# Row maxima and exponentials over pairs of PSUM banks in a decoder layer with differential attention

## The chip, the cores and the metric

The kernel runs on the 8 cores of one Trainium2 chip, every core with the same program. Each core computes the attention part for all 32 batches (it needs batch statistics over all of them) and the feed-forward part for its own 4. The metric is the time in microseconds (us) of the slowest core; the median of 3 runs is 401.18 us (400.92 to 403.31).

## What is computed

```python
# x: 32 batches x 128 rows x 128; ctx: 32 x 120 x 128; 16 heads, each with two maps of depth 4
q, k, v = split(x @ w_qkv.T)
def sdpa(qi, ki): return softmax(qi @ ki.T * scale) @ v          # 128 x 128 scores for each of 32 maps
o = rms_norm(sdpa(q1, k1) - lam * sdpa(q2, k2)) * w              # per head
x = layernorm(x + o @ w_proj.T + b_proj)
x = layernorm(x + softmax(x @ ctx.T) @ ctx)                      # cross attention
xn = batchnorm(x) over all 32 batches                            # needs all of them
x = layernorm(x + product-key top-8 feed-forward of xn)          # own 4 batches
```

## The kernel before

**Stage 1** treats the 32 batches in a software pipeline of `STEPS` steps `i`, each cut into 8 slots `c`. An operation of batch `b` stands in a given slot of step `i = b + lag`; every engine has its own instruction queue with that order written out, and semaphores (`s1[...]`) tie the queues together. `LAST1` (12) is the number of steps from a batch's first operation to its last, so there are 44 steps. The engines are TensorE (PE), VectorE (DVE), ScalarE (ACT), GpSimd (POOL) and the DMA queue of SyncE (SP).

**The scores.** Each batch has 32 maps, 4 (`MC`) to a slot `k`. They are computed twice. The S stream (line 1212) has the query rows on the partitions: four matmuls of 32 rows by 128 columns fill one PSUM bank of 512 columns, and DVE takes the row maxima of it (line 802, `nmax`). The maxima are split in two bf16 parts (POOL, lines 458 and 460), turned (PE, 1252), copied (ACT, `nmT`) and written by DMA (SP, 396) into spare rows of `q4`, so that the ST stream (line 1218), which computes the transposed scores, has them subtracted already. ACT takes the exponential of each bank of ST (line 610, `p32`). `stream(start, i, c)` says which batch and which of its 8 slots a stream is at, from the slot at which it starts (`AT_S` 18, `AT_MAX` 19, `AT_ST` 35, `AT_EXP` 36). The slot `k` also fixes which quarter of the PE array's rows is used: `map_rows(k)` is rows 32·(k % 4) to 32·(k % 4)+31. With 18 and 35, S and ST are at neighbouring slots and so in different quarters.

**Banks.** S alternates between banks 4 and 5 (`s_bank[k % 2]`), ST between 6 and 7. PE may write slot `k` once the reader of slot `k-2` is done: `s_max` and `exp_ok` up to `k - 1`.

**The rest of a step on PE**: the product with v (`weigh`, line 1161, 8 matmuls to a call; two calls in slot 0 and two in slot 4), the turn of that result (`turn_back`, 1173), the qkv product of the newest batch (1243), the output projection (1274), cross-attention scores (1283) and product (1237), and transposes of the maxima, of `on`, `x1`, `p2` and `x2` (1252, 1256, 1259, 1265, 1268). DVE evacuates and normalises: `rs` and `oa` (785, 790), `od` (857), `oss`, `y1`, `st1`, `mv1`, `nmax2`, `y2`, `st2`, `mv2`, `xstats`, `qk_rest`. ACT makes the copies from PSUM (all at line 556, by a helper), `lnv`, `guess` and `p2`. `keep_busy` (1084) and line 1207 issue matmuls on zeros.

**The end of stage 1.** `fold_keys` (1133) and `own_products` (1144) prepare the feed-forward between the last steps, at `FOLD_AT` and `OWN_AT`; ACT evacuates the latter through Gelu (595), after a load of another table (680). When all 32 `xstats` are there, line 891 aggregates them; stage 2 follows and is not touched.

## Time and profile before

| | |
|---|---|
| time, median of 3 runs | 401.18 us |
| the profiled execution's own time, and its span on the slowest core (core 7) | 404.11 us, 401.8 us |
| spans of the 8 cores | 393.6 to 401.8 us |
| PE busy (matmul) | 331.4 us, 82% |
| DVE busy | 333.8 us, 83% |
| ACT busy | 266.0 us, 66% |
| POOL busy | 206.0 us, 51% |
| row maxima, line 802 | 256 instructions, 171.7 us |
| exponentials, line 610 | 256 instructions, 148.7 us |

The first row is what the kernel is judged by; the second is one execution, on which all rows below rest. Busy times overlap between engines. PE's granted clock is a share of full speed, 2.4 GHz.

### The profile page before, as it was taken

The numbers are of one execution on the slowest core, as the hardware profiler recorded it, in microseconds if no ns is written. First come the engines' busy times: TensorE is split into PE (matmuls) and PEld (weight loads), VectorE is DVE, ScalarE is ACT, GpSimd is POOL, SyncE is SP. The second block draws the span as 40 slices with busy tenths as digits, with TensorE's granted clock in tenths as the row PEclk, the third lists the DMA queues.
The fourth block names the chain that finished last, engine by engine and source line by source line (L and its number), as shares of the span: only waits on it lengthen the run. The fifth ranks groups of instructions, "written<-read, shape, count | busy, mean of one in ns | idle before, by whom it ended". The sixth has DMA issues, their size and how long they took to land.

```text
span 401.8 us, 13418 instructions; the slowest of 8 cores (393.6 to 401.8 us)
## 1 busy us (share of the span) xinstructions
PE 331.4 (82%) x4815; PEld 207.1 (52%) x4815; DVE 333.8 (83%) x1123; ACT 266.0 (66%) x761; POOL 206.0 (51%) x593
## 2 busy tenths in 40 slices
PE   8699999999999999999999999999988720035664
PEld 3344545556555565555555655565676500034564
DVE  5278878999999999999999999996555599998593
ACT  3425879899988998899889998888622541014220
POOL 1112245566777678767777677867752210652200
PEclk9899989999999999999999999999957875555856
DMA  2984954565679745654564447610000300000000
GB/s 67 195 138 91 130 109 81 119 110 113 96 127 95 124 88 116 123 111 88 108 124 107 93 99 120 69 29 3 2 2 0 105 0 1 0 4 5 2 10 22
DMA packets 91817, 30.38 MB, mean 76 GB/s; under 512 B 76008, under 2 KB 91368, under 8 KB 91624
## 3 DMA queue, kind: packets, MB, share of 16 engines
q1 hardware_dynamic: 91608, 29.45, 39.9%
q8 instruction: 40, 0.66, 0.7%
q14 instruction: 25, 0.20, 0.2%
q10 hardware_dynamic: 144, 0.07, 0.1%
HBM read 11.94 MB, written 0.26 MB: 30 GB/s over the span
## 4 chain that ended last, share of the span: by engine, by line
PE 54%; ACT 14%; DVE 12%; issue 12%; POOL 4%; DMA 2%; SPq 1%; POOLq 0%; DVEq 0%; ACTq 0%
PE psum L1212 14%; PE psum L1161 9%; ACT qk_parts L556 6%; ACT p L610 5%; PE psum L1243 5%; PE psum L1173 4%; PE psum L1218 3%; PE psum L1274 3%; PE psum L1237 2%; PE psum L1084 2%; DVE nmax L802 2%; PE psum L1330 2%; DMA bias_t<-in_L_attn_b_proj 2%; PE psum L1256 2%; DVE top L920 1%
## 5 line engine op out<-in xcount | busy, mean ns | idle before, releaser
L802 DVE TENSOR_REDUCE nmax<-psum 128x4 f32<-128x512 f32 x256 | 171.7, 676 | 10.2 <-PE psum L1212 8.9
L610 ACT ACTIVATE p<-psum 128x512 f32<-128x512 f32 x256 | 148.7, 615 | 16.1 <-PE psum L1218 15.3
L1212 PE MATMUL psum<-k,q 32*128 32x128 bf16 x1024 | 91.2, 215 | 8.5 <-ACT p L610 4.7
L1218 PE MATMUL psum<-q,k 32*128 32x128 bf16 x1024 | 94.3, 217 | 0.6 <-ACT p L610 0.5
L1212 PEld LDWEIGHTS psum<-k,q 32*128 32x128 bf16 x1024 | 55.6, 92 | 71.1 <-issue 34.7
L1161 PE MATMUL psum<-p,vp 128*32 128x256 f32 x1024 | 69.5, 389 | 0.2 <-ACT p L610 0.2
L1218 PEld LDWEIGHTS psum<-q,k 32*128 32x128 bf16 x1024 | 56.4, 93 | 3.6 <-ACT p L610 2.0
L481 POOL TENSOR_TENSOR qk_parts<-qk_rest,qk_parts 128x128 bf16<-128x128 f32 x32 | 14.6, 455 | 68.3 <-ACT qk_parts L556 68.3
L556 ACT ACTIVATE qk_parts<-psum 128x384 bf16<-128x384 f32 x64 | 27.9, 489 | 24.7 <-PE psum L1243 24.5
L1161 PEld LDWEIGHTS psum<-p,vp 128*32 128x32 f32 x1024 | 26.8, 109 | 18.4 <-ACT p L610 0.8
L1243 PE MATMUL psum<-w_qkv,xT_all 128*128 128x384 f32 x64 | 27.9, 518 | 0.0
L556 ACT ACTIVATE qk_parts<-qk_rest 128x256 bf16<-128x256 f32 x64 | 24.4, 461 | 3.8 <-DVE qk_rest L840 3.8
L1330 PE MATMUL psum<-yhi,xhot 64*64 64x16 f16 x384 | 10.6, 194 | 18.8 <-POOL ylo L268 12.5
L1084 PE MATMUL psum<-idle 128*128 128x512 bf16 (+1 forms) x76 | 22.1, 408 | 1.3 <-POOL idle L428 1.3
L873 DVE BATCH_NORM_STATS2 xstats<-psum 128x6 f32<-128x128 f32 x32 | 9.5, 297 | 16.4 <-ACT p2T L556 14.5
L556 ACT ACTIVATE pv_s<-psum 128x512 f32<-128x512 f32 x32 | 20.4, 638 | 2.3 <-PE psum L1161 2.3
L524 POOL TENSOR_TENSOR cand<-top 128x512 f32<-128x512 f32 x2 | 8.9, 4456 | 24.3 <-DVE top L920 24.3
L1173 PE MATMUL psum<-ident_p,pv_s 128*128 128x128 f32 x128 | 21.0, 286 | 0.1
L1330 PEld LDWEIGHTS psum<-yhi,xhot 64*64 64x64 f16 x384 | 9.9, 141 | 19.5 <-issue 19.4
L556 ACT ACTIVATE wsb<-psum 64x512 f32<-64x512 f32 x12 | 7.5, 627 | 17.5 <-PE psum L1330 14.2
L475 POOL TENSOR_TENSOR rstd<-ve,neg_half 128x1 f32<-128x1 f32 x32 | 17.7, 552 | 0.0
L499 POOL TENSOR_TENSOR rstd<-ve,neg_half 128x1 f32<-128x1 f32 x32 | 17.6, 551 | 0.0
(180 smaller groups left out, 738.8 us busy)
## 6 DMA issues: line engine op xcount, KB each, us to landing
xT_all<-in_xT SPq DMA_DIRECT2D x8, 256.0 KB, 3.7
x_all<-in_x SPq DMA_DIRECT2D x8, 256.0 KB, 3.8
cT_all<-in_ctxT SPq DMA_DIRECT2D x8, 240.0 KB, 3.7
c_all<-in_ctx SPq DMA_DIRECT2D x8, 240.0 KB, 3.6
wq_s<-in_L_ffn_w_q SPq DMA_DIRECT2D x16, 64.0 KB, 2.5
iota_t<-const_iota SPq DMA_DIRECT2D x1, 1024.0 KB, 4.8
gel<-in_L_ffn_key_in SPq DMA_DIRECT2D x4, 128.0 KB, 7.0
k<-qk_parts SPq DMA_TRANSPOSE x32, 3.3
```

Source lines behind the costliest of these rows:

```text
L475: nc.gpsimd.tensor_tensor(rstd1[:, :], ve1[:, :], neg_half[:, 0:1], ALU.pow).then_inc(s1["rstd1_ok"], 1)
L499: nc.gpsimd.tensor_tensor(rstd2[:, :], ve2[:, :], neg_half[:, 0:1], ALU.pow).then_inc(s1["rstd2_ok"], 1)
L556: copy = lambda o, i: nc.scalar.activation(o, i, ACT.Copy)
L610: nc.scalar.activation(p32[:, k, :], st_bank[k % 2][:, :], ACT.Exp, scale=SCALE).then_inc(s1["exp_ok"], 1)
L802: nc.vector.tensor_reduce(nmax[b % 2][:, MC * k:MC * k + MC], s_bank[k % 2][:, :].rearrange("q (g k) -> q g k", g=MC), AX.X, ALU.max, nega ...
L1084: mm(bank[1][:, 0:n], idle[:, 0:128], idle[:, 0:n], start=True, stop=True)
L1161: last = mm(pv_bank[VW * g:VW * g + VW, 2 * T * (n // 2):2 * T * (n // 2) + 2 * T], values[:, at:at + VW], p32[:, 2 * n:2 * n + 2, T * g:T ...
L1173: last = nc.tensor.transpose(turned_at(m), pv_s[:, m, :], ident_p[:, :])
L1212: last_s = mm(s_bank[at % 2][:, cols], q4[scored % DEEP][rows, slot, :], k4[scored % DEEP][rows, slot, :], start=True, stop=True)
L1218: last_st = mm(st_bank[k % 2][:, cols], k4[b % DEEP][rows, slot, :], q4[b % DEEP][rows, slot, :], start=True, stop=True)
L1243: mm(qkv_ps, xT_all[b // CHUNK % RING][:, b % CHUNK, :], w_qkv[:, :], start=True, stop=True).then_inc(s1["qkv_ps"], 1)
L1330: last = mm(o, xhot[p][CA * a:CA * a + CA, t // 2, :, t % 2], y[p][CA * a:CA * a + CA, t // 2, :, t % 2], start=(n == 0), stop=(n == 1))
```

## The change

Both streams are laid out in pairs of slots. PE writes slots `k` (even) and `k+1` into the two banks of a stream; then one `tensor_reduce` reads banks 4 and 5 together (1024 columns, 8 maxima a row) and one exponential reads banks 6 and 7 together (1024 columns). PE waits once for each pair, at the even slot, until the reader of the whole pair before is done (`s_max` and `exp_ok` up to `k`). Both streams start on even slots, 14 and 30, 16 apart, so that they are at the same `k`.

All other work of a step moves to odd slots with new lags; in slot 1 PE does the maxima's transpose, `turn_back` and qkv, in slot 3 one `weigh` and three transposes, in slot 5 one `weigh`, the x2 transpose, projection, `s2` and `pv2`, in slot 7 two `weigh`. DVE does `rs`, `oa`, `od` back to back in slot 1. On ACT `lnv` and `guess` stand together in slot 5. The pipeline is 3 steps shorter (`LAST1` 9). PSUM banks 0 to 2 are shared out anew, the second homes for `s2` and `pv2` in the last steps go. q and k are handed to their transposing DMAs one by one. The matmuls on zeros stand differently. `fold_keys`, `own_products` and the Gelu come 2 to 3 steps earlier. The diff, cut to its core; the rest of it moves the same operations to the slots and lags named here:

```diff
-        LAST1 = 12
-        LATE = B + 6
+        LAST1 = 9
+        LATE = B + 2
         STEPS = B + LAST1
-        AT_S, AT_MAX, AT_ST, AT_EXP = 18, 19, 35, 36
+        AT_S, AT_MAX, AT_ST, AT_EXP = 14, 14, 30, 30
...
-        qkv_ps, p2T_ps, x2T_ps = bank[0][:, 0:384], bank[0][0:S, 0:128], bank[0][:, 128:256]
+        qkv_ps, s2_ps, pv2_ps = bank[0][:, 0:384], bank[0][:, 0:S], bank[0][:, 128:256]
-        nmT_ps, proj_ps, s2_ps = bank[2][0:2 * MAPS, 384:512], bank[2][:, 128:256], bank[2][:, 256:256 + S]
-        oT_ps, x1T_ps, pv2_ps = bank[2][:, 0:128], bank[2][:, 128:256], bank[2][:, 256:384]
+        proj_ps, x2T_ps = bank[1][:, 0:128], bank[1][:, 128:256]
+        oT_ps, x1T_ps, p2T_ps, nmT_ps = bank[2][:, 0:128], bank[2][:, 128:256], bank[2][0:S, 256:384], bank[2][0:2 * MAPS, 384:512]
-        s2_of = lambda b: s2_ps if b + 9 < LATE else bank[1][:, 0:S]
-        pv2_of = lambda b: pv2_ps if b + 11 < LATE else pv_bank[:, 0:128]
...
-        X1_LATE, X2_LATE = LATE - 2 - 8, LATE - 2 - 11
+        X1_LATE, X2_LATE = LATE - 7, LATE - 9
...
-                    sp.wait_ge(s1["lo_ok"], b + 1)
+                    sp.wait_ge(s1["lo_ok"], 2 * b + 1)
                     wait(sp, s1["st_ps"], SLOTS * (b - DEEP + 1))
+                    turned(q4[b % DEEP][:, :, :], 0, b, qT_in)
+                    sp.wait_ge(s1["lo_ok"], 2 * b + 2)
                     turned(k4[b % DEEP][:, :, :], 1, b, kT_in)
-                    turned(q4[b % DEEP][:, :, :], 0, b, qT_in)
...
-                    if live(b):
+                    if live(b) and k % 2 == 1:
                         act.wait_ge(s1["st_ps"], upto(b, SLOTS, k + 1))
-                        nc.scalar.activation(p32[:, k, :], st_bank[k % 2][:, :], ACT.Exp, scale=SCALE).then_inc(s1["exp_ok"], 1)
+                        nc.scalar.activation(p32[:, k - 1:k + 1, :], psum[:, 6:8, :], ACT.Exp, scale=SCALE).then_inc(s1["exp_ok"], 2)
...
+                    b = i - 5
+                    if c == 5 and live(b):
+                        act.wait_ge(s1["oss_ok"], b + 1)
+                        nc.scalar.activation(lnv[:, :], oss[:, :], ACT.Ln, scale=DOWN).then_inc(s1["lnv_ok"], 1)
+                        act.wait_ge(s1["lnv_ok"], b + 1)
+                        nc.scalar.activation(guess[:, :], lnv[:, :], ACT.Exp, scale=-0.5).then_inc(s1["guess_ok"], 1)
+                    if c == 7 and live(i - 4):
+                        weighted_values(i - 4)
...
+                if i == B + 4:
+                    folded_keys()
                 if i == B + 6:
-                    folded_keys()
-                if i == B + 9:
                     nc.scalar.preload_act_table_set("gelu_and_others")
                     gelu(0)
-                if i == B + 11:
+                if i == B + 8:
                     gelu(1)
...
-                    if live(b):
+                    if live(b) and k % 2 == 1:
                         dve.wait_ge(s1["s_ps"], upto(b, SLOTS, k + 1))
-                        nc.vector.tensor_reduce(nmax[b % 2][:, MC * k:MC * k + MC],
-                                                s_bank[k % 2][:, :].rearrange("q (g k) -> q g k", g=MC), AX.X, ALU.max,
-                                                negate=True).then_inc(s1["s_max"], 1)
-                    if c == 1 and live(i - 6):
-                        head_values(i - 6)
+                        nc.vector.tensor_reduce(nmax[b % 2][:, MC * (k - 1):MC * k + MC],
+                                                psum[:, 4:6, :].rearrange("q s (g k) -> q (s g) k", g=MC), AX.X, ALU.max,
+                                                negate=True).then_inc(s1["s_max"], 2)
+                    b = i - 5
+                    if c == 1 and live(b):
+                        head_sums(b)
+                        head_values(b)
+                        dve.wait_ge(s1["oa_ok"], b + 1)
+                        a = oa[b % 2][:, :, :, :].rearrange("p (b s) g e -> p s b (g e)", s=2)
+                        nc.vector.scalar_tensor_tensor(od[b % 2][:, :, :], a[:, 1], neg_lam[:, :],
+                                                       a[:, 0], ALU.mult, ALU.add).then_inc(s1["od_ok"], 1)
...
+                at = SLOTS * i + c
                 if i == 0 and c >= 3:
                     keep_busy(512, 512, 512)
-                if i == 1 and c >= 3:
+                if i == 1 and 3 <= c < 6:
                     keep_busy(512)
-                if i == 2 and c >= 2 or i == 3 or i == 4 and c < 3:
-                    keep_busy(512, 256)
-                if i == 4 and c >= 3:
-                    keep_busy(512)
-                if i == 2 and c == SLOTS - 1:
+                if AT_S <= at < AT_ST and c % 2 == 1:
+                    keep_busy(512, 256, 512, 256)
+                if at == AT_S + 5:
                     keep_busy(512, 512, 512, 512, 512)
+                if AT_ST <= at < 5 * SLOTS and c % 2 == 1:
+                    keep_busy(512, 512)
...
+                if n == 0:
+                    wait(pe, s1["pvs_ok"], b)
...
-            FOLD_AT = {B + 4: [0], B + 5: [1]}
-            OWN_AT = {B + 7: [(0, 0), (0, 1)], B + 8: [(0, 2), (0, 3)], B + 10: [(1, 0), (1, 1)],
-                      B + 11: [(1, 2), (1, 3)]}
+            FOLD_AT = {B + 2: [0], B + 3: [1]}
+            OWN_AT = {B + 5: [(0, 0), (0, 1)], B + 6: [(0, 2), (0, 3)], B + 7: [(1, 0), (1, 1)],
+                      B + 8: [(1, 2), (1, 3)]}
+            WEIGH_AT = {3: (0,), 5: (1,), 7: (2, 3)}
...
-                        wait(pe, s1["s_max"], upto(b, SLOTS, k - 1))
+                        if k % 2 == 0:
+                            wait(pe, s1["s_max"], upto(b, SLOTS, k))
...
-                        wait(pe, s1["exp_ok"], upto(b, SLOTS, k - 1))
-
-                    if i == 5 and c in (1, 3, 5, 6, 7) or i == 6 and c in (1, 3, 6):
-                        mm(st_bank[k % 2][:, 0:256], idle[:, 0:128], idle[:, 0:256], start=True, stop=True)
+                        if k % 2 == 0:
+                            wait(pe, s1["exp_ok"], upto(b, SLOTS, k))
+
+                    if live(b) and i in (5, 6, 7, 8) and c % 2 == 0:
+                        n = 512 if i < 7 else 256
+                        mm(st_bank[k % 2][:, 0:n], idle[:, 0:128], idle[:, 0:n], start=True, stop=True)
...
-                    if c in (0, 4) and live(i - 5):
-                        weigh(i - 5, c // 2)
-                        weigh(i - 5, c // 2 + 1)
...
+                    b = i - 3
+                    if c == 1 and live(b):
...
+                        mm(nmT_ps, nm_parts[:, :, :, :].rearrange("q g p k -> q (g p k)"), ident_h[:, :], start=True,
+                           stop=True).then_inc(s1["nmT_ps"], 1)
+                    b = i - 5
+                    if c == 1 and live(b):
...
+                        turn_back(b)
+                    b = i
+                    if c == 1 and live(b):
...
+                        mm(qkv_ps, xT_all[b // CHUNK % RING][:, b % CHUNK, :], w_qkv[:, :], start=True, stop=True).then_inc(s1["qkv_ps"], 1)
+                    if live(i - 4):
+                        for n in WEIGH_AT.get(c, ()):
+                            weigh(i - 4, n)
```

## Rows read from the trace of the kernel before

**Rows 1.** The page: its first line.
```profile
span 401.8 us, 13418 instructions; the slowest of 8 cores (393.6 to 401.8 us)
```
**Rows 2.** Stretches: us, then busy time (x count) of PE, PEld, DVE, ACT, POOL, then clock, DMA, GB/s.
```profile
220.00:240.00 20.00, 19.19 (x273) 11.65 (x263) 18.77 (x56) 18.44 (x57) 14.38 (x46) 1.00 0.43 93
```
**Rows 3.** Groups by line and shape, 100 to 260 us: busy us, mean ns of one.
```profile
L802 DVE TENSOR_REDUCE nmax<-psum 128x4 f32<-128x512 f32 x157 | 105.7, 673 | 0.1
L610 ACT ACTIVATE p<-psum 128x512 f32<-128x512 f32 x158 | 92.3, 619 | 6.7 <-PE psum L1218 6.6
...
L790 DVE TENSOR_TENSOR oa<-psum,rs 128x256 f32<-128x256 f32 x20 | 8.3, 414 | 0.0
...
L857 DVE SCALAR_TENSOR_TENSOR od<-oa,neg_lam 128x128 f32<-128x128 f32 x20 | 6.8, 341 | 0.0
L785 DVE RECIPROCAL rs<-psum 128x32 f32<-128x32 f32 x20 | 6.8, 340 | 0.0
...
L819 DVE TENSOR_REDUCE nmax<-psum 128x1 f32<-128x120 f32 x20 | 5.5, 273 | 0.0
```
**Rows 4.** The chain that ended last, in order of time: start us, us, what.
```profile
60.86 0.14 issue
```
**Rows 5.** Timeline of a steady step and the next: start us, us, engine, line, operation.
```profile
152.33 0.49 PE L1237 MATMUL psum<-c_all,p2T 120*128 120x128 f32 x2
152.65 0.81 PE L1243 MATMUL psum<-w_qkv,xT_all 128*128 128x384 f32 x2
153.40 0.23 PE L1212 MATMUL psum<-k,q 32*128 32x128 bf16 x1
...
155.52 0.23 PE L1252 MATMUL psum<-ident_h,nm_parts 128*64 128x128 bf16 x1
...
156.27 0.22 PE L1212 MATMUL psum<-k,q 32*128 32x128 bf16 x1
...
160.78 0.81 PE L1243 MATMUL psum<-w_qkv,xT_all 128*128 128x384 f32 x2
```
**Rows 6.** Timeline around one slot, both streams live.
```profile
266.23 0.23 PE L1212 MATMUL psum<-k,q 32*128 32x128 bf16 x1
266.24 0.22 PE L1218 MATMUL psum<-q,k 32*128 32x128 bf16 x1
...
266.27 0.67 DVE L802 TENSOR_REDUCE nmax<-psum 128x4 f32<-128x512 f32 x1
266.30 0.21 PE L1212 MATMUL psum<-k,q 32*128 32x128 bf16 x1
...
267.00 0.23 PE L1212 MATMUL psum<-k,q 32*128 32x128 bf16 x1 [0.38 <-DVE nmax L802]
...
268.25 1.27 DVE L802 TENSOR_REDUCE nmax<-psum 128x4 f32<-128x512 f32 x2
```
**Rows 7.** Timeline of PE where only the ST stream is left.
```profile
283.76 0.66 PE L1173 MATMUL psum<-ident_p,pv_s 128*128 128x128 f32 x4
284.25 0.39 PE L1274 MATMUL psum<-w_pt,oT 128*128 128x128 f32 x2
...
284.79 0.39 PE L1218 MATMUL psum<-q,k 32*128 32x128 bf16 x4
285.11 1.07 PE L1161 MATMUL psum<-p,vp 128*32 128x256 f32 x16
...
286.11 0.41 PE L1218 MATMUL psum<-q,k 32*128 32x128 bf16 x8
```
**Rows 8.** Timeline of the end of stage 1: last exponentials, fold, first Gelus, aggregate.
```profile
286.54 1.09 ACT L610 ACTIVATE p<-psum 128x512 f32<-128x512 f32 x2 [0.39 <-PE psum L1218]
...
295.04 3.48 PE L1133 MATMUL psum<-keys_t,wq_s 128*128 128x32 f32 x16
...
312.45 2.07 ACT L595 ACTIVATE gel<-psum 128x512 f32<-128x512 f32 x4
...
317.26 1.02 DVE L891 BATCH_NORM_AGGREGATE bmv<-xstats 128x2 f32<-128x192 f32 x1
```
**Rows 9.** The two streams by source line: ns min/median/max, first and last start us.
```profile
L1212 PE MATMUL psum<-k,q x1024: 211/214/309, 18.5 to 272.6; 32*128 32x128 bf16 x171
...
L1218 PE MATMUL psum<-q,k x1024: 211/214/309, 34.8 to 286.3; 32*128 32x128 bf16 x171
```

More of the change, by code:

```diff
@@ L666, in _ @@
[L666 to L671 removed]
+                            copy(v[:, n, :, at, :], qk_rest[b % 2][:, n, :, :].unsqueeze(2).to_broadcast(
+                                [T, MAPS, 2, HD])).then_inc(s1["mid_ok"], 1)
@@ new lines, in _ @@
+                    b = i - 7
+                    if c == 7 and live(b):
+                        act.wait_ge(s1["nmax2_ok"], b + 1)
+                        wait(act, s1["y2_ok"], upto(i - 8))
+                        nc.scalar.activation(p2[:, :], s2_ps, ACT.Exp, bias=nmax2[:, :],
+                                             accum_out=sum2[:, :]).then_inc(s1["p2_ok"], 1)
+                    b = i - 9
+                    if c == 7 and 0 <= b < OWN:
+                        act.wait_ge(s1["xst_ok"], b + 1)
+                        copy(x2t_own[:, b, :], x2T_ps).then_inc(s1["x2T_ok"], 1)
@@ L810, in _ @@
+                    b = i - 6
+                    if c == 5 and live(b):
                         dve.wait_ge(s1["proj_ps"], b + 1)
-                        wait(dve, s1["s2_ps"], upto(i - 10))
                         if first_of_chunk(b):
@@ new lines, in _ @@
+                    b = i - 9
+                    if c == 5 and live(b):
+                        wait_norm(pe, 2, b + 1)
+                        nc.tensor.transpose(x2T_ps, x2_of(b), ident[:, :]).then_inc(s1["x2T_ps"], 1)
+                    b = i - 6
+                    if c == 5 and live(b):
+                        pe.wait_ge(s1["oT_ok"], b + 1)
+                        mm(proj_ps, oT[:, :], w_pt[:, :], start=True, stop=True).then_inc(s1["proj_ps"], 1)
+                    if c == 5 and (live(i - 7) or live(i - 8)):
+                        wait(pe, s1["rest_ok"], upto(i))
+                        wait(pe, s1["y2_ok"], upto(i - 9))
+                        wait(pe, s1["p2_ok"], upto(i - 8))
@@ L1269, in _ @@
[L1269 to L1283 removed]
+                        mm(pv2_ps, p2T[:, :], c_all[b // CHUNK % RING][:, b % CHUNK, :], start=True, stop=True).then_inc(s1["pv2_ps"], 1)
```

350 lines of the change are left out of this document (150 added, 200 removed).

## The prediction, made before the changed kernel was run

> **What bounds the kernel now.** I began with the page for the span [rows 1] and went to the table of stretches, since the shares are means over stages that differ. In a steady stretch of 20 us PE is busy 19.19, DVE 18.77 and ACT 18.44, at full granted clock [rows 2]: three engines close to full, so no single one can be called the bound, and a saving on one of them is worth only what the others let through. Then the timeline for the period: the qkv product starts at 152.65 and again at 160.78, a step of 8.13 us [rows 5], 1.02 us a slot. From the groups, eight row maxima cost DVE 8 x 0.67 and eight exponentials cost ACT 8 x 0.62 in a step [rows 3], the two largest items on these engines.
>
> The second thing to see is the double buffering. At 266.27 DVE still reads one bank while PE has begun at 266.23 to fill the other; the slot at 267.00 starts 0.06 after the maximum of 266.27 ends at 266.94, and the view names that maximum as what released it [rows 6]. The reading of one bank lies beside the writing of the next. A chain of write, read, write exists, but it has two slots (2.04 us) to close.
>
> Last, the frame: the S stream runs from 18.5, ST from 34.8 [rows 9], the last exponentials end at 286.54 + 1.09 = 287.6, stage 1 ends with the aggregate at 317.26 [rows 8], and 84.5 us of stage 2 follow, which the change leaves alone.
>
> **What it removes.** Half of the maxima and exponentials as instructions. Two maxima of 512 columns in a row take 1.27 us [rows 6], which bounds one of 1024 from above; from below, the maximum over 120 columns takes 0.273 and over 512 0.673 [rows 3], 1.02 ns a column, so 0.673 + 512 x 1.02 ns = 1.20. I take 1.20, as it is the same operation with one start less. Two exponentials in a row take 1.09 [rows 8]; one cannot be under the 0.62 of 512 columns and should save a start as DVE's does (0.07), so I take 1.05 and keep 0.9 to 1.25 (twice 0.62) for the range; for DVE the top of the range is 1.35, twice 0.673. Gain in busy time: 4 x 0.07 us a step on DVE, 4 x 0.04 on ACT.
>
> **What it adds: a closed chain.** With one reader for both banks and one wait for both, PE cannot write anything of a stream while its reader works. Four matmuls of one quarter start 0.06 apart (266.23 to 266.30; four take 0.39 with the last one's 0.21) [rows 6, 7]. S and ST are now at the same `k`, so a slot's eight go through the same quarter: the last starts 7 x 0.06 = 0.42 after the first, the last of S 0.36. The odd slot uses the next quarter, and I take it to run beside the even one: at 286.11 eight matmuls of two adjacent slots, in two quarters, took 0.41 together, where a lone slot's four took 0.39 [rows 7]; one after the other they would need 0.18 + 0.06 + 0.39 = 0.63. The readers start 0.25 after the last matmul starts (it starts at 286.31, the exponential at 286.54) [rows 7, 8]. PE resumes 0.06 after a maximum [rows 6] and 0.14 after an exponential, the piece of the chain that is called issue [rows 4]. So a pair takes at least:
>
> DVE side 0.36 + 0.25 + 1.20 + 0.06 = 1.87 us; ACT side 0.42 + 0.25 + 1.05 + 0.14 = 1.86 us.
>
> Four pairs: 7.5 us, already most of the 8.13.
>
> A rule of the Trainium skill speaks against this. The trace shows two quarters' matmuls interleaved, 0.41 for eight [rows 7]. The page "PSUM — Partial Sum Buffer", section "Engine vs sequencer instructions", says that matmuls start and complete in program order; by it the odd slot's eight would follow the even slot's eight, and its time is the first rival below.
>
> **The step, pair by pair.** Other PE work starts 0.14 after the last start (284.79 + 0.18 to 285.11) [rows 7], so at 0.42 + 0.14 = 0.56.
> - Slots 0 and 1: maxima's transpose 0.16 (estimate: a fifth of the five small ones in 155.52 to 156.27), `turn_back` 0.49 (283.76 to 284.25), qkv 0.75 (152.65 to 153.40) [rows 5, 7]: 1.96, above the 1.87.
> - Slots 2 and 3: PE needs 0.56 + one `weigh` 0.50 (half of 285.11 to 286.11) + 0.4. But in slot 1 DVE does `rs`, `oa`, `od` one after another, each waiting for the one before. Its maximum hands over at 0.36 + 0.25 + 1.13; then 0.34 + 0.41 + 0.26 [rows 3] and two waits of about 0.05: free at 2.85. The next maximum could begin at 1.96 + 0.61 = 2.57. It is 0.28 late, and PE waits for it: 2.15.
> - Slots 4 and 5: 0.56 + 0.50 + transpose 0.15 + projection and `s2` 0.54 (284.25 to 284.79) + `pv2` 0.32 (152.33 to 152.65) + 0.08 to turn round [rows 5, 7]: 2.15, PE's own.
> - Slots 6 and 7: two `weigh`, 1.56 with the start; 1.87 stands.
>
> Sum 8.13 us. ACT's work between two exponentials (qkv copies in slot 1, `lnv` after `guess`, `pv_s` and `p2` in slot 7) fits to about 0.1 us, so I write 8.2: against 8.13, nothing gained. What DVE and ACT save by half the starts is spent by the engine that waits for PE to refill.
>
> **Queues that the moved work passes.** POOL is busy 14.38 of 20 us [rows 2], so about 5.9 of a step; its order is new, but each product is due a pair or more after it is ready. On SP the maxima's DMA now has slots 1 to 6 (4.4 us), before it had slot 6 to the next 3 (5 us); the two transposing DMAs follow it and are due a step later. I cost both queues at nothing. If a DMA of maxima came late, the whole pair and both readers would stand still.
>
> **Beginning, ramp and end.** S starts when the keys are turned, as before (18.5). A pair of S alone takes 0.18 + 0.25 + 1.20 + 0.06 = 1.7; eight pairs and the long filler make 14.3, so ST starts at 32.8, 2.0 earlier. ST then needs: its first pair 1.9, step 4 7.5, steps 5 and 6 8.8 each (a 512-column filler before each even slot, about 0.3 with the turn-round, is now in the closed chain), steps 7 and 8 8.45, 23 steps of 8.2, step 32 8.0, step 33 7.8, step 34 8.5 (fold in it), the rest 5.2. That is 261.6 us. Before it was 287.6 - 34.8 = 252.8, since its early steps took 7 to 8. Loss 8.8. From the last exponential to the aggregate it was 317.3 - 287.6 = 29.7 us, seven steps; now five. The bare chain of the last batch (weigh, turn, norm, projection, norm, cross attention, norm) adds up to some 16 to 17 us by the durations of these operations; to that come the second fold (1.9 at full clock, 3.48 at half [rows 8]), own products and a table load with four Gelus (2.07 [rows 8]) that now stand ahead of the last `p2T` copy. I take 22.7, gain 7.0. Stage 2 unchanged.
>
> **Sum.** -2.0 + 8.8 - 7.0 = -0.2 us on a span of 401.8. The profiled execution's own time was 404.11, 2.3 above its span; the same difference is put on the median of 401.18: **401 us**.
>
> **Rivals.**
> - *The two quarters do not overlap* (slower; chance 0.2). Eight and eight in sequence lengthen every write by about 8 x 0.06 = 0.45. The pair becomes 2.3, slots 4 and 5 2.6, the step about 9.5, over some 29 steps +38: **440 us**. For it: here sixteen instructions would have to be passed, in the row only eight. Against it: rows 7. It decides from the point where the odd slot starts more than 0.1 late; half of it gives 420.
> - *The chain closes later than I take it* (slower; 0.2). A maximum of 1.35 and an exponential of 1.25 make the pair 2.0 to 2.06 in the three pairs that the chain sets, +0.45 a step: **414 us**.
> - *Shorter than summed* (faster; 0.22). The step is 7.85 because DVE's three operations cost less wait and ACT's exponential is at 0.95, and the last five steps take 20: 23 x -0.35 and -2.7 give **390 us**. For it: PE's own need in the new order is only 0.56 x 4 + 5 = 7.2.
> - *No change that matters*, as summed (0.38): 394 to 409 by itself.
>
> **Chances.** About 1% (4 us) is what a measurement of this kernel can tell from no change. The summed case lies mostly within it, with tails to both sides. Faster by over 1%: 0.24. Within: 0.34. Slower: 0.42. The range must hold the second and third rival and half of the first: 388 to 422; a strict order of all matmuls lies outside.
>
> **What would show it.** Right: a period of the qkv product of 8.0 to 8.4; sixteen matmuls whose starts span 0.4 to 0.5 at each even slot; a maximum of 1.2 and an exponential near 1.05; PE idle before even slots, released by the maximum after slots 1 and 3; S idle gaps on DVE where before there were none; 22 to 24 us from the last exponential to line 891. Wrong: starts that span 0.85 (first rival), a maximum above 1.3, a wait on the maxima's DMA, a clock below full in the steady steps because PE pauses in each pair, or a period outside 7.9 to 8.5.

## The result, and the profile after

The changed kernel takes 453.69 us (median of 4 runs, 451.41 to 455.83) against 402.25 us of the kernel before in the same runs (400.92 to 403.79): a ratio of 1.128, 95% interval 1.119 to 1.136. The forecast was 401, with 388 to 422 as its range. It is slower than every rival too; the first, 440 us, stood outside the range already. Executions in which the cores of one die ran longer and at a lower clock than those of the other are left out of all ratios and intervals; of e3_one_bank_readers and e12_before_one_quarter that leaves one execution each, 415.8 and 602.5 us, and the profiles of e3_one_bank_readers and e4_fillers show executions that are left out.

The page of the profiled execution; its own time was 455.34, its slowest core is core 2:

```profile
span 453.4 us, 13327 instructions; the slowest of 8 cores (442.1 to 453.4 us)
...
PE   7688989999999999998999999998998763005764
...
PEclk9696665799999999999999999997579588555558
```

Against [rows 1] that is 51.6 us more of span. In stage 1 the clock row (a slice is 11.3 us) has two wide dents that the ramp and the end of the streams fall into: four slices of 6, 6, 6 and 5 from 34 to 79 us, and 7, 5, 7 from 306 to 340 us.

The same stretch as [rows 2], then four others of core 2, then the last of them on core 7 (us, busy time with count of PE, PEld, DVE, ACT, POOL, clock, DMA, GB/s):

```profile
220.00:240.00 20.00, 18.67 (x254) 11.89 (x253) 17.89 (x41) 17.15 (x41) 12.91 (x42) 1.00 0.52 104
```
```profile
40.00:60.00 20.00, 18.23 (x162) 8.89 (x162) 9.32 (x13) 9.78 (x18) 2.90 (x6) 0.66 0.26 58
60.00:80.00 20.00, 18.27 (x148) 10.65 (x153) 8.75 (x14) 9.79 (x21) 6.39 (x23) 0.51 0.32 58
80.00:100.00 20.00, 18.62 (x221) 11.79 (x223) 14.01 (x27) 13.64 (x32) 6.66 (x22) 0.90 0.33 64
310.00:330.00 20.00, 19.60 (x181) 12.65 (x185) 12.44 (x28) 9.14 (x22) 9.55 (x30) 0.57 0.09 22
```
```profile
310.00:330.00 20.00, 17.48 (x248) 10.83 (x246) 14.63 (x44) 15.03 (x34) 11.03 (x37) 1.00 0.06 13
```

In the steady part the clock is full, but all three busy engines are less busy than before: DVE 17.89 for 18.77, ACT 17.15 for 18.44. In the ramp the clock is at its lower level, 1.2 GHz, for some 40 us. There PE counts as busy for 18 of 20 us while its readers are half idle (DVE 9.32 and 8.75).

The groups that answer to [rows 3], 100 to 260 us, and the waits of the same stretch:

```profile
L794 DVE TENSOR_REDUCE nmax<-psum 128x8 f32<-128x1024 f32 x72 | 88.1, 1223 | 16.1 <-PE psum L1201 15.5
L607 ACT ACTIVATE p<-psum 128x1024 f32<-128x1024 f32 x72 | 73.8, 1025 | 21.0 <-PE psum L1207 20.2 <-issue 0.3
```
```profile
PEld psum L1201 <- DVE nmax L794: 35.0, 54, 1.2
ACT p L607 <- PE psum L1207: 20.2, 49, 0.8
DVE nmax L794 <- PE psum L1201: 15.5, 40, 0.5
```

A maximum of 1.22 us and an exponential of 1.03: the forecast's 1.20 and 1.05. But before both, the reader sits idle for PE (15.5 and 20.2 us), and PE's weight loads wait for the reader (35.0 us). The exponential's idle time in [rows 3] was 6.7, the maximum's 0.1. Now the timeline of PE at one steady pair (L1201 is S, L1207 is ST, L1153 is `weigh`), and of another pair the first and the last start of S on PE, then the maximum on DVE (two fences):

```profile
202.10 0.22 PE L1201 MATMUL psum<-k,q 32*128 32x128 bf16 x1
202.16 0.21 PE L1207 MATMUL psum<-q,k 32*128 32x128 bf16 x1
202.22 0.21 PE L1201 MATMUL psum<-k,q 32*128 32x128 bf16 x1
202.28 0.21 PE L1207 MATMUL psum<-q,k 32*128 32x128 bf16 x1
202.33 0.23 PE L1201 MATMUL psum<-k,q 32*128 32x128 bf16 x2
202.39 0.23 PE L1207 MATMUL psum<-q,k 32*128 32x128 bf16 x2
202.44 0.23 PE L1201 MATMUL psum<-k,q 32*128 32x128 bf16 x2
202.50 0.23 PE L1207 MATMUL psum<-q,k 32*128 32x128 bf16 x2
202.57 0.21 PE L1201 MATMUL psum<-k,q 32*128 32x128 bf16 x1
...
202.74 0.21 PE L1207 MATMUL psum<-q,k 32*128 32x128 bf16 x1
202.88 0.64 PE L1153 MATMUL psum<-p,vp 128*32 128x256 f32 x8
```
```profile
209.35 0.23 PE L1201 MATMUL psum<-k,q 32*128 32x128 bf16 x1 [0.68 <-DVE nmax L794]
...
209.94 0.21 PE L1201 MATMUL psum<-k,q 32*128 32x128 bf16 x1
```
```profile
209.67 0.17 DVE L873 BATCH_NORM_AGGREGATE mv<-st 128x2 f32<-128x6 f32 x1
210.26 1.22 DVE L794 TENSOR_REDUCE nmax<-psum 128x8 f32<-128x1024 f32 x1 [0.42 <-PE psum L1201]
211.40 0.35 DVE L779 RECIPROCAL rs<-psum 128x32 f32<-128x32 f32 x1
```

Sixteen starts span 0.64 us (202.10 to 202.74), neither the 0.42 of the forecast nor the 0.85 or so of its first rival. Four starts come alone, then eight in twos (from 0.23 to 0.42), then four alone: the odd slot's matmuls begin when four of the even slot's eight are still to come. The Trainium skill's page "PSUM — Partial Sum Buffer", section "Engine vs sequencer instructions", has all matmuls start in program order; by these rows the next quarter's do pass, but not all of the eight, and the measurement decides here. The pairs begun at 209.35, 211.55, 213.79 and 216.12 take 2.20, 2.24, 2.33 and 2.18 us, 8.95 in all.

**The account on core 2.** ST starts at 35.5 (forecast 32.8), its last exponential ends at 345.6, the aggregate starts at 371.7. From ST's start to the last exponential that is 310.2 where the forecast had 261.6. It splits at the qkv products (first and last starts of each stretch):

| part | forecast | measured | difference |
|---|---|---|---|
| ST starts | 32.8 | 35.5 | +2.7 |
| ramp, fifth to eleventh qkv (39.2 to 111.3) | 50.2 | 72.1 | +21.9 |
| steady, to the 32nd (300.4) | 172.2 | 189.1 | +16.9 |
| the rest of ST's 261.6 | 39.2 | 48.9 | +9.7 |
| last exponential to aggregate | 22.7 | 26.1 | +3.4 |
| stage 2 | 84.5 | 81.6 | -2.9 |

The forecast for the ramp is the sum of its own steps (7.5 + 2 x 8.8 + 2 x 8.45 + 8.2 = 50.2), for the steady part 21 x 8.2. Together +51.7, the whole miss of the span. (261.6 is the total that the forecast states; its own terms add up to 262.0.) Two things were to be explained: a steady step of 9.0 for 8.2, and a clock that the forecast had taken as full.

### The profile page after: what moved, and what is told of

Read it like the earlier page. It is cut to its first block, busy times and chain, and to the rows that moved or that the text cites. A ratio compares the mean times of both kernels' runs of the same rounds, so it can differ in the third digit from the quotient of the medians.

```text
span 453.4 us, 13327 instructions; the slowest of 8 cores (442.1 to 453.4 us)
## 1 busy us (share of the span) xinstructions
PE 363.4 (80%) x4816; PEld 236.2 (52%) x4824; DVE 336.8 (74%) x996; ACT 272.7 (60%) x633; POOL 204.0 (45%) x592
## 4 chain that ended last, share of the span: by engine, by line
DVE 40%; PE 38%; issue 9%; ACT 4%; DMA 4%; POOL 2%; SPq 2%; DVEq 0%; POOLq 0%; ACTq 0%
DVE nmax L794 21%; PE psum L1201 10%; PE psum L1153 7%; PE psum L1207 7%; DVE oa L784 2%; DVE topi L918 2%; DMA bias_t<-in_L_attn_b_proj 2%; PE psum L1233 2%; PE psum L1284 2%; PE psum L1266 2%; PE psum L1073 2%; PE psum L1261 2%; DMA q<-nmT 2%; DVE rs L779 1%; PE psum L1277 1%
## 5 line engine op out<-in xcount | busy, mean ns | idle before, releaser
L794 DVE TENSOR_REDUCE nmax<-psum 128x8 f32<-128x1024 f32 x128 | 156.6, 1224 | 61.2 <-PE psum L1201 60.3
L607 ACT ACTIVATE p<-psum 128x1024 f32<-128x1024 f32 x128 | 131.2, 1025 | 63.4 <-PE psum L1207 62.6
L1201 PE MATMUL psum<-k,q 32*128 32x128 bf16 x1024 | 106.9, 226 | 23.9 <-DVE nmax L794 19.7
L1201 PEld LDWEIGHTS psum<-k,q 32*128 32x128 bf16 x1024 | 75.7, 97 | 69.1 <-DVE nmax L794 54.5
L1207 PE MATMUL psum<-q,k 32*128 32x128 bf16 x1024 | 106.9, 226 | 1.5 <-ACT p L607 1.0
L1153 PE MATMUL psum<-p,vp 128*32 128x256 f32 x1024 | 82.6, 421 | 0.0
L1207 PEld LDWEIGHTS psum<-q,k 32*128 32x128 bf16 x1024 | 77.2, 98 | 3.7 <-ACT p L607 2.9
L468 POOL CAST nm_parts<-nmax 128x32 bf16<-128x32 f32 x32 | 6.7, 211 | 96.9 <-DVE nmax L794 96.9
L477 POOL TENSOR_TENSOR qk_parts<-qk_rest,qk_parts 128x128 bf16<-128x128 f32 x64 | 27.8, 455 | 15.9 <-ACT qk_parts L553 15.9
L1153 PEld LDWEIGHTS psum<-p,vp 128*32 128x32 f32 x1024 | 24.6, 114 | 18.0 <-issue 4.7
L1331 PE MATMUL psum<-yhi,xhot 64*64 64x16 f16 x384 | 11.3, 199 | 17.5 <-POOL ylo L268 12.5
L447 POOL TENSOR_TENSOR osq<-od 128x128 f32<-128x128 f32 x32 | 12.9, 403 | 26.0 <-DVE od L809 25.9
```

The costliest lines, as they stand in the source:

```text
L477: nc.gpsimd.tensor_tensor(v[:, n, :, at, :], qk_rest[b % 2][:, n, :, :], v[:, n, :, MID_AT, :], ALU.subtract).then_inc(s1["lo_ok"], 1)
L607: nc.scalar.activation(p32[:, k - 1:k + 1, :], psum[:, 6:8, :], ACT.Exp, scale=SCALE).then_inc(s1["exp_ok"], 2)
L794: nc.vector.tensor_reduce(nmax[b % 2][:, MC * (k - 1):MC * k + MC], psum[:, 4:6, :].rearrange("q s (g k) -> q (s g) k", g=MC), AX.X, ALU.m ...
L1153: last = mm(pv_bank[VW * g:VW * g + VW, 2 * T * (n // 2):2 * T * (n // 2) + 2 * T], values[:, at:at + VW], p32[:, 2 * n:2 * n + 2, T * g:T ...
L1201: last_s = mm(s_bank[at % 2][:, cols], q4[scored % DEEP][rows, slot, :], k4[scored % DEEP][rows, slot, :], start=True, stop=True)
L1207: last_st = mm(st_bank[k % 2][:, cols], k4[b % DEEP][rows, slot, :], q4[b % DEEP][rows, slot, :], start=True, stop=True)
```

## The experiments

The first column of numbers is the median time, with its ratio to the kernel before on the same chip and the interval. "Step" is the mean of the 17 periods from the thirteenth qkv product to the thirtieth, "ramp" the time from the fifth to the eleventh, both on the slowest core of the profiled execution (in brackets the shortest ramp of any core). The kernels ran on several chips, on which the kernel before took 401.8 to 404.7 us, so between kernels a difference of 2 us is not told by the times alone.

| kernel | time, ratio | step | ramp |
|---|---|---|---|
| before | 402 | 8.17 | 45.9 (44.4) |
| after | 453.7, 1.128 (1.119 to 1.136) | 9.01 | 72.1 (66.0) |
| e1_interleaved | 426.7, 1.056 (1.050 to 1.062) | 8.59 | 58.5 (55.0) |
| e2_quarters | 421.8, 1.041 (1.035 to 1.048) | 8.30 | 54.2 (52.7) |
| e3_one_bank_readers | 415.8, 1.027 (one execution; all four 415.8 to 522.6) | 8.32 | 65.1 (50.6) |
| e4_fillers | 454.2, 1.125 (1.117 to 1.132) | 8.98 | 72.9 (60.2) |
| e6_one_bank_quarters | 405.1, 1.007 (1.002 to 1.012) | 8.24 | 46.3 (46.3) |
| e7_od_later | 419.4, 1.045 (1.040 to 1.050) | 8.27 | 53.2 (52.2) |
| e8_pairs_in_before | 417.3, 1.040 (1.034 to 1.045) | 8.52 | 50.1 (50.1) |
| e9_no_chain_fillers | 416.4, 1.034 (1.030 to 1.038) | 8.15 | 49.7 (48.7) |
| e10_interleaved_fillers | 427.1, 1.065 (1.059 to 1.071) | 8.53 | 59.9 (56.6) |
| e11_one_bank_13 | 410.0, 1.019 (1.012 to 1.026) | 8.26 | 51.2 (46.2) |
| e12_before_one_quarter | 602.5 (one execution; all four 602.5 to 606.6) | 14.94 | 79.7 (48.5) |
| e13_turned_order | 415.5, 1.034 (1.028 to 1.041) | 8.34 | 56.0 (52.3) |
| e14_turned_order_best | 409.2, 1.021 (1.016 to 1.026) | 8.37 | 50.1 (48.2) |
| e15_before_turned | 402.9, 1.002 (0.999 to 1.005) | 8.12 | 44.1 (44.1) |

Theory A: a pair takes long to write because S and ST go through the same quarter. Theory B: the order and the quarters don't matter, the closed chain does.

### The order within a pair

```diff
-                            rows, slot = map_rows(at), MC * (at // MC) + s
...
+                        for d in range(2 if c % 2 == 0 else 0):
...
+                                rows, slot = map_rows(at + d), MC * ((at + d) // MC) + s
...
+                                rows, slot = map_rows(k + d), MC * ((k + d) // MC) + s
```

> The changed kernel, with the sixteen matmuls of a pair all issued at the even slot and the two slots alternating, so that neighbours in program order go to different quarters of TensorE. Theory A (the write of a pair is long because a slot's eight matmuls of one quarter stand in a row, and the other quarter's can pass only some of them): the sixteen starts span about 0.42 us instead of 0.64, the period of the qkv product falls from 8.95 to about 8.2, and the time by about 15 to 18 us, to about 437. Theory B (the order of the matmuls does not matter; the closed chain of write, read and hand-over does): span and period stay at 0.64 and 8.95, and the time stays at 454.

One pair of it on PE (L1202 is S, L1208 is ST):

```profile
207.76 0.23 PE L1202 MATMUL psum<-k,q 32*128 32x128 bf16 x2 [0.57 <-DVE nmax L794]
207.82 0.22 PE L1208 MATMUL psum<-q,k 32*128 32x128 bf16 x2
...
208.16 0.22 PE L1208 MATMUL psum<-q,k 32*128 32x128 bf16 x2
208.31 0.42 PE L1153 MATMUL psum<-p,vp 128*32 128x256 f32 x4
```

All sixteen in twos, 0.41 from first to last: the number that the forecast had assumed for program order as it was. The pairs from 205.52 on take 2.24, 2.19, 2.02 and 2.04 us, 8.49 for 8.95. Theory B falls. Theory A's starts came as expected, its step of 8.2 did not: 8.59 over seventeen periods. The gain of 27 us is more than the 15 to 18 expected: 14 of it lie in the ramp.

### The quarters

```diff
-        AT_S, AT_MAX, AT_ST, AT_EXP = 14, 14, 30, 30
+        AT_S, AT_MAX, AT_ST, AT_EXP = 12, 12, 30, 30
```

> The changed kernel with the S stream and its maxima two slots earlier (12 instead of 14), so that at one even slot S and ST go through different quarters of TensorE: a pair then uses all four, each for four matmuls. Theory A (the quarters set how long a pair takes to write): the starts of the sixteen span 0.2 to 0.45 us, the period falls from 8.95 to between 7.8 and 8.3, and the time to 430 to 438. Theory B (the closed chain alone): nothing changes but the stream of S that begins 2 us earlier, 452 to 455.

The starts now span 0.21 and the step is at the upper edge of what theory A expected; the time, 421.8, is 8 us below it. The clean form of the same edit came later: nothing moved in time, only ST's slots taken in another order.

```diff
-                            rows, slot = map_rows(k), MC * (k // MC) + s
+                            rows, slot = map_rows(k ^ 2), MC * (k // MC) + s
...
+                n = n ^ 1
```

(The exponential writes `p32` at `k ^ 2` too, and the first and last product of a sum in `weigh` go by the old `n`.)

> The changed kernel with nothing moved in time: only the order in which ST goes through its slots is turned (2, 3, 0, 1, 6, 7, 4, 5), so that at one even slot S and ST use different quarters of TensorE. Theory A (the collision of the quarters is the failing step): starts of the sixteen within 0.2 to 0.25 us, period 8.2 to 8.4 as in e2_quarters, ST still starts at 32 to 35, so the time is 3 to 6 us below that of e2_quarters, 415 to 419. If the gain of e2_quarters came from the two slots of lead of S instead, the period stays at 8.95 and the time at 450.

415.5: **38.2 of the 53 us that were missed hang on which quarter ST goes through.** The forecast's step of 8.2 is then met, in part by luck: ST starts at 30.8 to 33.3 (forecast 32.8), and on core 0 the ramp takes 53.3 (forecast 50.2) and the step 8.18, but the sixteen starts span 0.21 there, where the forecast had 0.42. The steps of the eight cores lie between 8.18 and 8.38. The slowest two, 2 and 3, showed a granted clock of 0.81 from 10 to 171 us, but cores 6 and 7, at 1.00 in the steps, had 8.36 and 8.34 too, so the clock does not explain these.

### Readers of one bank

```diff
-                        if k % 2 == 0:
-                            wait(pe, s1["s_max"], upto(b, SLOTS, k))
+                        wait(pe, s1["s_max"], upto(b, SLOTS, k - 1))
...
+                                                s_bank[k % 2][:, :].rearrange("q (g k) -> q g k", g=MC), AX.X, ALU.max,
```

(and the same for the exponential and its wait)

> The changed kernel with its new layout kept, but one maximum and one exponential of 512 columns for each slot and PE waiting for the reader of the slot before the last, as the kernel before does: the chain has two slots to close again. If the closed chain of the pairs is what lengthens the steady step (theories A and B both say so), the period returns to 8.1 to 8.3 and the ramp to steps of 8 to 9 us at full granted clock, and the time is 400 to 412. Rival C (the relayout itself costs: S and ST in one quarter, the other work moved): the period stays above 8.7 and the time above 435.

> The kernel with one-bank readers in the new layout (e3_one_bank_readers, step 8.24 us in the steady part), and in addition the S stream two slots earlier, so that S and ST go through different quarters as in e2_quarters. It fills the table of two by two: closed chain and one quarter 8.95, closed chain and different quarters 8.29, two slots to close and one quarter 8.24. Theory A (the collision of the quarters costs time only because the readers wait for the whole pair): here it buys nothing, the step is 8.15 to 8.3 and the sixteen matmuls in a row still shorten to about 0.2 us. Rival (the collision costs PE time of its own, about 0.4 us in each pair, whatever the readers do): the step falls well below 8.0.

The step of the first is as expected (most single steps 8.25), its ramp is not: on seven of eight cores of the profiled execution the clock lay at 0.50 for 14 to 34 us, and in another execution one core took 520.3 us at a mean clock of 0.663, where the other seven took 411.5 to 426.5. With the quarters parted as well, no core's clock leaves 1.00 between 28 and 104 us, the ramp is 46.3 and the time 405.1, 1.007 of the kernel before: the new layout alone, without the merged readers, costs little. The table of steps is as theory A has it: closed chain and one quarter 9.0, either one undone 8.3, both 8.2. The collision costs the steady step something only because a reader waits for the whole pair. But 11 us of time went with it (415.8 to 405.1; by the ratios 8) in a kernel whose step did not care, and this is what the theory had no place for. The 11 rest on one execution of e3_one_bank_readers.

### The merged readers alone

The kernel before, its own placement, with the pair's readers and waits; the sixteen matmuls are issued at the even slot, ST starts a slot later, and the fillers in ST's banks stand in even slots too:

```diff
-        AT_S, AT_MAX, AT_ST, AT_EXP = 18, 19, 35, 36
+        AT_S, AT_MAX, AT_ST, AT_EXP = 18, 18, 36, 36
```

> The kernel before with the merged readers alone: its own placement of all other work, one maximum and one exponential for each pair of banks, the sixteen matmuls of a pair issued together at the even slot, S at 18 and ST at 36 so that a pair uses all four quarters. It tells the merged readers from the relayout. Theory A (with four quarters the pair's own chain is 0.2 + 0.25 + 1.2 + 0.06 = about 1.75 us and hides beside PE's 2 us of work): step 8.1 to 8.6, time 402 to 418. Rival (a closed chain always costs, since all of an engine's other work must lie between its readers): step above 8.7, time above 425.

417.3 with a step of 8.52, inside theory A's numbers: in this placement the merged readers with their waits cost 15 us, without a collision. One pair of four takes 2.61 (on core 1, the rows below). In it PE waits for DVE's `qk_rest`, which stands behind a maximum of 1.21 (L802; `p`'s transpose is L1268):

```profile
206.36 0.42 DVE L840 TENSOR_TENSOR qk_rest<-psum,qk_parts 128x256 f32<-128x256 f32 x1
```
```profile
206.84 0.33 PE L1268 MATMUL psum<-ident,p 128*120 128x128 f32 x1 [0.30 <-DVE qk_rest L840]
...
207.54 0.66 PE L1173 MATMUL psum<-ident_p,pv_s 128*128 128x128 f32 x4
```

### The clock

```diff
-                    keep_busy(512, 256, 512, 256)
+                    keep_busy(*[512] * 6)
...
-                    keep_busy(512, 512)
+                    keep_busy(*[512] * 5)
```

> The changed kernel with more filler matmuls between slots: 6 x 512 columns instead of 512, 256, 512, 256 in the odd slots in which S runs alone, and 5 x 512 instead of 2 x 512 in the odd slots of the first step or so of ST. Theory D (the long steps of the ramp, 14.9, 12.7, 14.7 and 10.7 us, are work at the lower granted clock that PE's pauses bring on): the granted clock stays at 1.00 from 34 to 60 us, the steps fall to about 9 to 10.5, and the time falls by 10 to 16 us, to about 438 to 444. Rival (the ramp is long by its waits, the low clock is only what follows): the steps stay within 1 us of those of the changed kernel and the time stays at 452 to 456.

By the time the rival holds, by the cores theory D does in part. Five cores ran the ramp at 1.00, in 60.2 us each, against 66.0 to 72.1 in the changed kernel. Cores 4 and 6 fell to 0.50 from about 56 us on for some 37 us, took 73 and set the end. Within one execution, with the same instructions, the lower clock cost 13 us of ramp. The time did not move because it is the slowest core's: in the execution of 454.2 us too, core 6 took 452.1 at a mean clock of 0.864, the others 437.7 to 443.6 at 0.89 to 0.90.

The collision alone, in the kernel before, is one slot's difference:

```diff
-        AT_S, AT_MAX, AT_ST, AT_EXP = 18, 19, 35, 36
+        AT_S, AT_MAX, AT_ST, AT_EXP = 18, 19, 34, 35
```

> The kernel before with ST and its exponentials one slot earlier (34 and 35 instead of 35 and 36), nothing else: S and ST then go through the same quarter of TensorE in every slot, eight matmuls in a row of one quarter instead of four and four. It puts the collision alone into the kernel with two banks to go on with. Theory A (a longer write costs nothing while the reader works on the other bank): step 8.1 to 8.25, time 401 to 405. Rival (the collision costs PE's own time in every layout, 0.2 us in each of eight slots): step 9 or more, time above 425.

602.5 us. The number is within the rival's (step 9 or more, above 425), its mechanism is not what happened: where the clock held, the step is 8.37, not 9, and the rest is clock, which neither theory had. Core 0 at the fall and later, then the same late stretch on core 2:

```profile
34.00:36.00 2.00, 1.95 (x15) 1.03 (x13) 0.85 (x2) 1.58 (x5) 0.41 (x2) 1.00 1.01 184
36.00:38.00 2.00, 2.00 (x20) 1.18 (x19) 1.82 (x4) 1.52 (x4) 0.00 (x0) 1.00 0.43 121
38.00:40.00 2.00, 2.00 (x18) 1.31 (x17) 1.02 (x2) 1.48 (x5) 0.86 (x2) 0.67 0.00 0
```
```profile
200.00:220.00 20.00, 20.00 (x153) 12.43 (x146) 10.78 (x30) 9.65 (x28) 6.59 (x22) 0.50 0.36 67
```
```profile
200.00:220.00 20.00, 20.00 (x275) 13.71 (x271) 18.65 (x54) 17.98 (x53) 12.43 (x40) 1.00 0.50 106
```

Six of eight cores fall to 1.2 GHz between 37 and 48 us and stay there until 470 to 480 us, close to the end of their streams, with steps of 14.94; cores 2 and 6 hold 1.00 from 17 to 268 us, have steps of 8.37 and spans of 416.8 and 424.7. The other three executions are alike: 17 of their 24 cores took 594 to 604 us at a mean clock of 0.56 to 0.57, seven 408 to 423 at 0.87 to 0.91. PE counts as busy for 1.95, 2.00 and 2.00 of 2 us ahead of and in the fall, and for 20.00 of 20 long after it; on the other five cores that fell it is 2.00 in every 2 us from 28 us to the fall. The page "TensorE: Matmul & The Clock Gate" of the Trainium skill, section "HAM oscillation — how this bites in real kernels", lays such falls to gaps in which PE waits. These rows show a fall with no gap over 0.05 us in 2 us, and the measurement decides here. The last question was whether the shared quarter or ST's earlier slot did it:

> e12_before_one_quarter (603 us, six of eight cores at a granted clock of 0.50 through nearly all of stage 1) with the same slots for everything, ST still one slot earlier than in the kernel before, but ST's slots taken in the order 2, 3, 0, 1, 6, 7, 4, 5, so that S and ST are two quarters apart in every slot. Theory A (the low clock comes with the shared quarter): the clock is 1.00 from 40 to 250 us on every core, the step 8.1 to 8.2 and the time 399 to 403, as the kernel before or 1 us less. Rival (the low clock came with the earlier slot of ST, by its waits): it stays near 600 us with stretches at 0.50.

Its core 0 in the same stretches, 60 to 80 and 200 to 220 us:

```profile
60.00:80.00 20.00, 19.19 (x293) 10.72 (x285) 18.90 (x46) 18.01 (x49) 11.74 (x39) 1.00 0.61 124
200.00:220.00 20.00, 18.77 (x269) 11.59 (x266) 18.45 (x55) 18.34 (x57) 14.32 (x42) 1.00 0.44 92
```

402.9 us, from an edit that moves nothing in time and only turns the order of ST's slots, and with it which quarter ST uses in each. The clock is 1.00 on seven cores throughout the ramp and on core 3 but for one dip of 3.4 us. That settles it for these slots: **with S and ST in one quarter PE's granted clock falls on most cores and stays down, and 200 us hang on it here.** Why the chip grants less then, and why some cores are spared, is not shown; what the rows show is the pairing.

In the changed kernel pauses take part. Its clock first falls between 33 and 39 us on all eight cores, for 14 to 34 us. Core 1 of it there, then core 1 of e13_turned_order, which has the same slots:

```profile
32.00:34.00 2.00, 1.14 (x19) 0.81 (x18) 0.87 (x2) 0.20 (x1) 1.17 (x4) 1.00 0.02 6
34.00:36.00 2.00, 1.21 (x18) 0.86 (x16) 0.98 (x1) 0.83 (x1) 0.10 (x1) 0.87 0.59 113
```
```profile
32.00:34.00 2.00, 0.97 (x18) 0.40 (x18) 1.22 (x1) 1.02 (x1) 1.28 (x4) 1.00 0.00 0
34.00:36.00 2.00, 1.95 (x27) 0.94 (x31) 1.22 (x1) 1.33 (x3) 0.00 (x0) 1.00 0.91 175
```

PE is busy for only 1.14 and 0.97 of 2 us, so both pause. With the quarters parted six of eight cores do not fall to 0.50 at this place and the other two for 3.4 us each; with the quarter still shared but the pauses filled (e4_fillers) no core falls between 20 and 53 us. Taking away either one took away most of the first fall.

> e1_interleaved (426.7 us; both streams still in one quarter at a time, but neighbours in program order in different ones) with the more filler matmuls of e4_fillers in the ramp. On core 0 of e1_interleaved, which ran at 1.00 throughout the ramp, the stretch from the fifth to the eleventh qkv product took 55.0 us, on core 4, which had 16 us at 0.50, 59.9. If the clock is all that differs, every core comes to about 55 and the time falls by 2 to 4 us, to 422 to 425. If fillers cost what they give, it stays at 426 to 428, as e4_fillers did against the changed kernel.

427.1, nothing gained, although five cores now ran the ramp at 1.00. Cores 1, 2 and 6 still dipped, and the full-clock ramp of core 0 takes 56.7 with these fillers where it took 55.0 without: fillers cost what they give.

### Towards a faster version

In e2_quarters the difference `od` goes behind the next maximum, the sum `oss` behind the one after it:

```diff
+                    b = i - 5
+                    if c == 3 and live(b):
                         dve.wait_ge(s1["oa_ok"], b + 1)
...
-                    if c == 3 and live(b):
-                        dve.wait_ge(s1["osq_ok"], b + 1)
...
+                    if c == 5 and live(b):
+                        dve.wait_ge(s1["osq_ok"], b + 1)
```

> e2_quarters with one product of VectorE moved behind the next pair's maximum: the difference of the heads (od, 0.35 us) from slot 1 to slot 3, and the sum of squares that follows from it (oss) from slot 3 to slot 5. In e2_quarters the pair of slots 2 and 3 takes 2.44 us where the others take 1.88 to 2.07, and its maximum begins 0.97 us after the pair is begun, when od ends. If that row of VectorE's products sets this pair, it falls to about 2.1, the step from 8.29 to about 8.0, and the time by 5 to 9 us below e2_quarters. If something else sets it (PE's own work or the exponentials), the step stays at 8.2 to 8.3 and the time within 2 us of e2_quarters.

The pair of 2.44 is gone: steady pairs on core 1 are 2.09, 1.97, 2.09 and 1.90 us, 8.05. But other steps of that core are longer, its mean is 8.18 for 8.30, not 8.0, and the 5 to 9 us did not come: 419.4 is 2.4 below e2_quarters, but on its own chip the ratio is 1.045 for 1.041, so no gain in time is shown.

The chain's fillers and the row of five left out on top of that:

```diff
-                if at == AT_S + 5:
-                    keep_busy(512, 512, 512, 512, 512)
...
-                    if live(b) and i in (5, 6, 7, 8) and c % 2 == 0:
-                        n = 512 if i < 7 else 256
-                        mm(st_bank[k % 2][:, 0:n], idle[:, 0:128], idle[:, 0:n], start=True, stop=True)
```

> e7_od_later without the filler matmuls in the banks of ST in steps 5 to 8 (0.21 and 0.11 us each at the full clock, in each even slot, inside the closed chain) and without the row of five fillers at the sixth slot of S. If they only cost time, the ramp from the fifth to the eleventh qkv product shortens by about 4 us and the S-only part by 1 us: 5 us less than e7_od_later. Rival (they hold PE's granted clock up): without them stretches at half clock come back between 40 and 90 us on some cores, and the slowest core's time is no shorter or longer than that of e7_od_later.

3 us less than e7_od_later on the same chip, with a ramp of 49.7 for 53.2. Short falls of the clock did appear between 53 and 74 us on six cores: both theories hold in part.

> e13_turned_order with the later heads' difference of e7_od_later and without the fillers inside the closed chain, as in e9_no_chain_fillers: the best version with pairs that the runs so far point to. e9_no_chain_fillers was 3 us below e7_od_later and that 2 to 3 below e2_quarters, so 5 us below e13_turned_order: 409 to 414. Theory A and its account of the closed chain (no pair can be shorter than 1.75 us plus what its readers' engines put between them, about 1.9, so a ramp of steps of 7.4 as in the kernel before is out of reach) say that it stays above 405. If it comes to 402 or less, that account is too strict.

> The new layout with one-bank readers, S one slot earlier (13), so that S and ST are one quarter apart as in the kernel before, and without the filler matmuls in ST's banks and the row of five at S's sixth slot. e6_one_bank_quarters had 405.1 us against 402.4 of before, with a step of 8.23 and ST starting 1 to 2 us later than in the kernel before. One slot of lead less gives 1 us, the fillers about 3: 401 to 404. If the granted clock falls in the ramp without them (stretches at 0.50 between 40 and 90 us), the time is above 408.

409.2 is the best version with pairs, above 405 as the account of the closed chain had it; its ramp is 48.2 to 50.1, four above the 44 of the kernel before. One-bank readers without fillers came to 410.0, worse than 405.1 with them: on five of eight cores the clock dipped between 36 and 44 us, on three of them again by 60; S was also a slot nearer to ST's quarter, so the two causes aren't parted here. No version beats the kernel before; e15_before_turned equals it.

## Why the prediction was wrong

- *The readers* (1.20 and 1.05) came close: 1.22 and 1.03. So was the direction of the argument right: what the merged readers save is spent by a chain that is now closed. e8_pairs_in_before puts a price on that without any collision, 15 us, and e14_turned_order_best 7 at best; the forecast had summed it to nothing.
- *The step that failed* is "The odd slot uses the next quarter, and I take it to run beside the even one", by which sixteen starts would span 0.42. The row of 286.11 in [rows 7] had two slots of four matmuls with nothing of the other stream between them. With eight in a row of one quarter the next quarter's start only when four are left: 0.64. The DVE side of a pair is then 0.59 + 0.32 + 1.22 + 0.07 = 2.20 (209.35 to 211.55), where the prediction had 0.36 + 0.25 + 1.20 + 0.06 = 1.87; the start of the reader was short by 0.07 too (the forecast's row gives 0.23, from 286.31 to 286.54; it took 0.25). Each of the four pairs is longer, by 0.24, 0.09, 0.18 and 0.31. The 0.09 of the second pair is mostly a misreading: the forecast took 0.26 for `od`, where [rows 3] has 0.341; with that it would have had 2.23 for this pair, and 8.21 for the step.
- *The first rival* had the mechanism in part: it decides from an odd slot "more than 0.1 late", and its half, 420, had that size. Its step of 9.5 was too long (9.0), its place for the damage, a sum over steps at full clock, too small.
- *The clock* was the second miss, nearly as large. The steps of the ramp (7.5, 8.8, 8.8, 8.45, 8.45) are summed as if it were full, without saying so, and among the signs of error only a low clock in the steady steps was named, for pauses of PE. It fell in the ramp and at the end of the stream. In the kernel before, e12_before_one_quarter and e15_before_turned show it fall with the shared quarter and without a pause; in the changed kernel's ramp the pauses had a part. An estimate for core 2 from cores that ran at 1.00: of the ramp's 72.1, e4_fillers' full-clock cores, which have more fillers to run, leave 60.2 (12 us of clock); of the time from the 32nd qkv to the last exponential, 45.2, core 7 needed 38.1 (7 us). That is 19 of the 51.7. Turning the order takes away 7 more in the ramp (60.2 to 53.3) and 17 in the steady part (189.1 to 21 x 8.18 = 171.8) on core 0 of e13_turned_order: 43 us together, 19 for the clock and 24 for the longer pairs. What is left, 8 or 9, are the ramp's 3, the start of ST 2.7, 2 to 3 at the end of the streams and 3.4 in the drain, less 2.9 in stage 2. This split rests on comparing cores of different executions and is good to a few us.
- *The drain* was 3.4 longer than the forecast. The chain ahead of the aggregate shows its terms (L674 the table load, L592 the Gelus, L1134 the own products):

```profile
363.72 1.28 ACT L674
...
365.51 1.57 ACT gel L592 x3
...
368.14 3.12 PE psum L1134 x8
```

The forecast named all three and gave a size only for the Gelus, 2.07. The table load and eight own products in front of the last transpose put 4.4 us into the chain. Stage 2 was 81.6 on core 2, and 80.7 to 84.6 on the cores of all runs: a spread, not an effect.

## What to carry to other kernels

Where small matmuls use only a quarter of the array, write down for each slot which quarter every stream uses, and keep streams that are live together apart; a shift of one stream by a slot can bring them onto each other, and one turned index undoes it. Two streams in one quarter cost little where a second bank lies ready and the clock holds (8.37 a step for 8.17), but the clock is what they put at risk. Before two banks get one reader, count the write of both banks, the hand-over and the read as one chain, and ask what else its engines have to do in that time.

## What the runs showed of the hardware that was not expected

- Eight matmuls of one quarter and eight of the next in program order: 0.64 us from first start to last. The same sixteen alternating between the two quarters 0.41, and in four quarters 0.21.
- A PE that is busy for 20.00 of 20 us can be granted 1.2 GHz for over 400 us (e12_before_one_quarter, six cores), while another core with the same instructions keeps 2.4 GHz until 268 us. Parting the quarters, with the same slots, kept it at 1.00 from 21 to 270 us on all cores but for one dip of 3.4 us.
- One maximum over 1024 columns of two banks takes 1.22 us and an exponential of the same size 1.03, 0.05 and 0.06 less than two of 512 columns in a row [rows 6, 8].
- More filler matmuls kept the clock of the ramp at 1.00 on five of eight cores and did not change the time (454.2 for 453.7), since in each execution at least one core still took over 451 us at a lower mean clock (in the profiled one two fell for 37 us).
